# Eight-core transformer and state-space block: one projection ordered earlier, GpSimd's two operations on the low rows given to other engines, and attention's denominators placed three exponentials later

### What does this kernel compute?

```python
h = _L0_tok_ref(x, L0_tok_weight, L0_tok_weighted_sum)            # [4, 512, 256]
h = jnp.concatenate([h, txt], axis=1)                             # [4, 640, 256]
h = h + _L0_attn_ref(_layernorm(h), ...)                          # 16 heads of 16, relative bias
h = h + _L0_ffn_ref(_layernorm(h), ...)                           # spiking MLP, five steps
h = h + _L1_attn_ref(_layernorm(h), ...)                          # state space, below
h = h + _L1_ffn_ref(_layernorm(h), ...)                           # ternary weights

# _L0_attn_ref
scores = jnp.einsum('bhqd,bhkd->bhqk', q, k) * scale + compute_bias(N, N, rel_bias_table)
out = jnp.einsum('bhqk,bhkd->bhqd', jax.nn.softmax(scores, axis=-1), v)

# _L1_attn_ref: x_in [B, 640, 256], 16 states for each of 256 channels
x, z = jnp.split(x_in @ W_in, 2, axis=-1)
proj = x @ W_x                                                    # delta_raw | B_ssm | C_ssm
delta = jax.nn.softplus(delta_raw @ W_dt + b_dt)
dA = jnp.exp(jnp.einsum('bld,dn->bldn', delta, A))
dBx = jnp.einsum('bld,bln->bldn', delta * x, B_ssm)
# step: h = dA_t * h + dBx_t;  y_t = einsum('bdn,bn->bd', h, C_t), over 640 positions
```

### What was edited?

There are four edits. (1) On the odd cores TensorE's order becomes u0, bc, x0, u1, x1, and ScalarE takes u1, its exponential and two of its four squares before the first unit's decay; the second softplus and the product with x1 come two units earlier (at units 4 and 6). (2) The low rows' copy goes from GpSimd to ScalarE and their subtraction to VectorE. (3) In the spiking stage TensorE projects x of the first 512 columns behind the last tile's transpose; ScalarE makes the norm's guess first, leaves two squares until after the last tile's copy, and takes the whole 640 columns of u and of the high part in the next stage. (4) In attention "den" stands three exponentials behind "keep".

```diff
-                            for kind in head.home:
+                            for kind in ("u", "bc"):
                                 head.project(pe, kind, y_ft, carried).then_inc(head_full, 1)
                         pe.wait_ge(after.normed, i + 1)
                         turn(pe, y_tok, i, 2 * n_tiles + i, turns, TWO_BANKS, backwards=place(i) != i)
+                    if carried_tiles:
+                        head.project(pe, "x", y_ft, carried).then_inc(head_full, 1)
...
-                        begin_head()
                         after.guess(act, neurons[-1], neurons[-1][0])
-                        end_head()
+                        act.wait_ge(head_full, 1)
+                        head_step(head.absolute(act, carried))
+                        head_step(head.exponential(act, carried))
+                        square_head(range(2))
                     for i in neurons[-1]:
                         keep_turned(act, i, 2 * n_tiles + i, turns, TWO_BANKS, place(i))
+                    if carried_tiles:
+                        square_head(range(2, len(LOG1P)))
...
-                    tail = [("keep", k // NT, 0), ("den", k // NT, 0)]
+                    tail = [("keep", k // NT, 0), *[None] * DEN_BEHIND, ("den", k // NT, 0)]
...
-    leading, following = (["u0", "bc", "x0", "x1"], ["u1"]) if first_out else (["u0", "bc", "x0", "u1"], [])
+    leading, following = (["u0", "bc", "x0", "u1", "x1"], []) if first_out else (["u0", "bc", "x0", "u1"], [])
...
-    EXP_AT, SOFTPLUS_AT, DX_AT = (1, 6, 8) if first_out else (2, 7, 9)
+    EXP_AT, SOFTPLUS_AT, DX_AT = (1, 4, 6) if first_out else (2, 7, 9)
...
-                act.wait_ge(x_taken, 2)
+                if not first_out:
+                    act.wait_ge(x_taken, 2)
                 act.wait_ge(u_taken, 2)
...
-                    head.keep_u(act, out_cols).then_inc(u_taken, 1)
+                    head.keep_u(act, cols).then_inc(u_taken, 1)
...
-            head.high_bc(act, out_cols).then_inc(bc_high, 1)
+            head.high_bc(act, cols).then_inc(bc_high, 1)
...
-            if not first_out:
-                take_abs(1)
+            act.activation(bc_mid[low, cols], bc_rest[low, cols], ACT.Copy).then_inc(bc_mid_done, 1)
+            take_abs(1)
+            n_early = 2 if first_out else 0
+            if first_out:
+                take_u(1)
+                take_exp(1)
+                take_squares(1, range(n_early))
             keep_b(0)
             for u in range(len(units)):
                 decays(u)
                 if u == 0:
                     if "x1" in leading:
                         take_x(1)
-                    if first_out:
-                        take_abs(1)
-                    take_u(1)
+                    if not first_out:
+                        take_u(1)
...
-                if EXP_AT <= u < EXP_AT + n_sq:
-                    take_squares(1, [u - EXP_AT])
+                if EXP_AT <= u < EXP_AT + n_sq - n_early:
+                    take_squares(1, [u - EXP_AT + n_early])
...
+            def low_of_bc():
+                dve.wait_ge(bc_mid_done, 1)
+                dve.tensor_tensor(bc_parts[low, cols], bc_rest[low, cols], bc_mid[low, cols], ALU.subtract)\
+                   .then_inc(bc_low_in, 1)
...
+                if not c:
+                    low_of_bc()
                 dve.wait_ge(u_taken, c + 1)
...
-            pool.wait_ge(bc_rested, 1)
-            pool.tensor_copy(bc_mid[low, cols], bc_rest[low, cols]).then_inc(bc_mid_done, 1)
-            pool.wait_ge(bc_mid_done, 1)
-            pool.tensor_tensor(bc_parts[low, cols], bc_rest[low, cols], bc_mid[low, cols], ALU.subtract)\
-                .then_inc(bc_low_in, 1)
```

More of the change, by code:

```diff
@@ L762, in _, with square_head @@
                         head_step = Chain(act, head_chain)
[L764 to L768, removed]
-                            head_step.note(head.square(act, i, carried))
[L771 to L776, removed]
+                    def square_head(which):
+                        for i in which:
+                            head_step.note(head.square(act, i, carried))
                     for n, mine in enumerate(neurons):
@@ L975, in attention @@
     SLOTS, LAG = 3, 3
-    SPLIT_AT, LEAD, AHEAD = 1, 3, 3
+    SPLIT_AT, LEAD, AHEAD, DEN_BEHIND = 1, 3, 3, 3
     max_units, tokens = HG * tiles, tiles * P
@@ L1026, in attention @@
             n_exp += 1
-            events += tail[0:1]
+            events += [e for e in tail[0:1] if e]
             tail = tail[1:]
@@ L1937, in _ @@
                         take_x(1)
-                    if first_out:
-                        take_abs(1)
-                    take_u(1)
+                    if not first_out:
+                        take_u(1)
                 keep_b(u + 1)
                 keep_c(u)
-                if u == EXP_AT:
+                if u == EXP_AT and not first_out:
                     take_exp(1)
-                if EXP_AT <= u < EXP_AT + n_sq:
-                    take_squares(1, [u - EXP_AT])
+                if EXP_AT <= u < EXP_AT + n_sq - n_early:
+                    take_squares(1, [u - EXP_AT + n_early])
                 if u == X1_AT and "x1" not in leading:
```

### What did one profiled run look like?

How to read it: one execution, slowest core, us unless ns; L and a number is a source line. 1 busy time by engine, 2 the same in 40 slices (tenths; PEclk the granted TensorE clock), 3 DMA queues, 4 the chain that set the end, 5 groups by cost and what they waited for, 6 DMA issues and landing times. The chain is left out here.

```text
span 357.9 us, 4527 instructions; the slowest of 8 cores (343.8 to 357.9 us)
## 1 busy us (share of the span) xinstructions
PE 264.1 (74%) x1461; PEld 150.6 (42%) x1461; DVE 236.6 (66%) x620; ACT 179.4 (50%) x382; POOL 158.5 (44%) x124
## 2 busy tenths in 40 slices
PE   5798959797998898779797799996564262175282
PEld 1587931243343333333225468883231020164272
DVE  0744449979858787683461866999492789899500
ACT  1022572065676467448691471614826878892020
POOL 6551044007999999980003000000032759996030
PEclk9999995579999899899898999999866555559768
DMA  5899258940005503303000000000100000000000
GB/s 132 281 247 246 104 138 209 223 77 3 1 2 127 65 2 122 158 4 120 1 2 0 0 2 0 1 2 0 30 0 0 0 1 0 0 3 1 0 2 20
DMA packets 14239, 20.80 MB, mean 58 GB/s; under 512 B 6217, under 2 KB 11001, under 8 KB 13698
## 3 DMA queue, kind: packets, MB, share of 16 engines
q1 hardware_dynamic: 13234, 19.13, 21.0%
q10 hardware_dynamic: 976, 1.33, 1.4%
HBM read 18.01 MB, written 2.50 MB: 57 GB/s over the span
## 5 line engine op out<-in xcount | busy, mean ns | idle before, releaser
L1423 DVE CUSTOM_DVE_ANT_0 psum<-psum,bias_q 128x640 f32<-128x640 f32 x80 | 64.9, 843 | 15.9 <-PE psum L240 15.7
L1539 ACT ACTIVATE arena<-psum 128x512 f32<-128x512 f32 x70 | 40.0, 600 | 27.4 <-DVE psum L1445 24.9
L240 PE MATMUL psum<-arena 114*128 114x512 bf16 (+1 forms) x160 | 42.1, 358 | 10.0 <-DMA arena<-qk_dram 3.9
L1445 DVE TENSOR_TENSOR psum<-psum,bias_q 128x256 f32<-128x256 f32 (+3 forms) x73 | 35.0, 498 | 14.6 <-PE psum L1362 13.3
L1702 POOL TENSOR_TENSOR bias_k<-bias_q,arena 128x512 f32<-128x512 f32 x26 | 32.1, 1263 | 18.0 <-ACT bias_q L1912 13.6
L1773 PE MATMUL psum<-arena,picks 96*128 96x128 bf16 (+1 forms) x59 | 15.8, 385 | 30.9 <-ACT bias_q L1912 15.9
L1906 ACT ACTIVATE psum<-arena,a_rep 128x512 f32<-128x512 f32 (+1 forms) x64 | 31.7, 531 | 12.4 <-DVE late L2036 6.8
L1362 PE MATMUL psum<-arena 114*128 114x512 bf16 (+3 forms) x80 | 28.6, 380 | 3.1 <-ACT bias_k L1539 1.9
L2036 DVE CUSTOM_DVE_ANT_0 psum<-psum,bias_k 128x512 f32<-128x512 f32 x32 | 21.9, 705 | 12.3 <-ACT psum L1906 6.4
L2071 POOL MEMSET late<- 128x512 f32 x1 | 0.5, 525 | 61.1 <-POOLq L86 61.1
L240 PEld LDWEIGHTS psum<-arena 114*128 114x128 bf16 x160 | 11.6, 104 | 37.2 <-DVE small L1423 19.1
(11 more groups left out here) (210 smaller groups left out, 603.5 us busy)
## 6 DMA issues: line engine op xcount, KB each, us to landing
bias_q<-strip_dram SPq DMA_DIRECT2D x4, 768.0 KB, 8.7
arena<-in_x SPq DMA_DIRECT2D x4, 512.0 KB, 10.2
arena<-qk_dram SPq DMA_DIRECT2D x12, 160.0 KB
arena<-qk_dram SPq DMA_DIRECT2D x20, 80.0 KB, 2.1
wfc<-in_wfc SPq DMA_DIRECT2D x1, 1024.0 KB, 17.3
wpj<-in_wpj SPq DMA_DIRECT2D x1, 1024.0 KB, 12.4
late<-in_wfc SPq DMA_DIRECT2D x1, 1024.0 KB, 6.1
late<-in_wpj SPq DMA_DIRECT2D x1, 1024.0 KB, 8.1
```

Of the source, the lines that this page charges most:

```text
L240: last = pe.matmul(out[:, a:min(a + 512, n)], lhsT, rhs[:, a:min(a + 512, n)], start=start, stop=stop)
L1423: dve.tensor_tensor_reduce(out=slot(e)[:, 0:L], in0=slot(e)[:, 0:L], in1=bias_q[:, w0:w0 + L], scale=1.0, scalar=LOWEST, op0=ALU.add, op1= ...
L1445: dve.tensor_tensor(ps, ps, left, ALU.add).then_inc(biased, 1)
L1539: act.activation(probs[k % 2 * per_kt + hh], slot(e)[:, 0:BANK], ACT.Exp).then_inc(exp_done, 1)
```

### How fast was the old version?

| | before |
|---|---|
| time, median of 3 runs (lowest to highest) | 362.67 us (359.93 to 363.26) |
| the profiled execution's own time | 360.09 us |
| span of its slowest core (core 1) | 357.9 us |
| odd cores 1, 3, 5, 7 | 357.9, 356.4, 355.7, 355.9 us |
| even cores 0, 2, 4, 6 | 346.7, 343.8, 346.3, 345.4 us |
| busy on core 1: PE, DVE, ACT, POOL | 264.1, 236.6, 179.4, 158.5 us |

### What happened to the run time?

New time over old: 0.9609, so faster.

| | before | after |
|---|---|---|
| time, median (lowest to highest) | 362.77 us (359.93 to 363.26) | 347.96 us (347.47 to 348.74) |
| ratio, 95% interval | | 0.9609 [0.9556, 0.9662] |
| profiled execution's own time | 360.09 us | 347.7 us |
| odd cores 1, 3, 5, 7, spans | 357.9, 356.4, 355.7, 355.9 | 345.6, 342.9, 343.6, 343.6 us |
| even cores 0, 2, 4, 6, spans | 346.7, 343.8, 346.3, 345.4 | 344.1, 344.6, 344.9, 343.3 us |

What follows compares the result with a forecast made beforehand. The prediction took the odd cores, 9 to 14 us behind the even ones, to set the time. It counted 5 us in the state-space stage and 3 us in attention, 8 us off 362.7 us: 354.8 us, range 351 to 359 us.

Steps and rivals of the forecast that it cites:

- The projection ahead of the first image states: Odd cores, start of state-space stage: projecting u1 during the first softplus removes most of 6.4 us of VectorE idle time.
- The second projection's later end: Odd cores, state-space stage: x1 ends about 4.0 us later, holding back B's first spread; about 1 us shows as cost.
- The head of the stage: State-space stage on the odd cores: its later head costs VectorE some 0.5 us.
- The low rows: State-space stage without GpSimd: VectorE's 1.90 us addition falls to about half, paying for its added subtraction; zero in sum.
- Fewer squares between the first units: State-space stage: two squares of 0.79 us leave the first units, worth about 1 us where ScalarE paces them.
- The state-space terms: State-space stage, odd cores: u1's projection, x1's later end, head, squares and low rows together counted as 5 us gained.
- Attention: Attention's denominators: VectorE's 6.2 us and TensorE's 4.4 us of waits over three groups can go; counted as 3 us.
- The way to the other side, 364 us: Late x1, held by x0's copy at low clock, delays first units; denominators displace waits, longer head shows: 364 us.
- The even cores stay well below: Whole kernel: odd cores, 9 to 14 us behind the even ones, set the time; even cores stay well below.

### Why was the prediction right in direction and wrong in size?

**The main cause.** Two removals of waits from the odd cores' chain made the time fall, about 6 us each by the traces. Attention's denominators, moved alone, took attention from 133.8 to 128.0 us and the time from 359.6 to 355.9 us; about half of what attention gained, by an estimate below, is TensorE's clock, which fell less often there. With the second half's projection and copies alone put back where they were, the kernel took 355.9 us, against 347.8 us on the same chip for a kernel that keeps them ahead and has only the low rows back on GpSimd. No kernel had the new order with the old place of the denominators, so that the two don't depend on each other is not shown.

**The projection ahead of the first image states: the step held, most of 6.4 us forecast, 6.0 us measured.** ScalarE's queue had u1's copies between the first two decays, and u1 was projected late; VectorE idled 4.64 and 1.76 us. After, the first and the third reduction lie 1.8 us apart and not 7.8. Part of this is the clock: in the kernel with the old order put back, u1 took 4.47 us in one core and 2.33 in the others, and the first two reductions were 5.86 and 3.76 us apart; before, with 3.8 to 4.0 us, they were 5.3 us apart. So some 1.5 us of the 6.0 come from the projection at full clock, an estimate; and the new order is not what gave it that clock, as three cores with the old order had it too. The Trainium skill, "TensorE: Matmul & The Clock Gate", section "What's actually happening", lists two rates of the clock gate, a half and a full one, 1.2 and 2.4 GHz. The traces agree: a projection of eight matmuls of 512 columns that takes 2.33 us at granted clock 1.00 takes 4.47 us at 0.50, and 4.00 us where the clock rose on the way (0.58 on average). The same page, section "Architectural detail: the array is 16× 32×32, not 1× 128×128", says that ScalarE's and VectorE's queues are strictly first in, first out; that agrees with the 4.33 us in which ScalarE stood at u1's copy with the second decay behind it.

**The second projection's later end: forecast as a cost of 1 us, measured as 0 to 0.5 us.** x1 ended later in the order but ran at full clock, 2.43 us where it took 4.36 to 4.51 us before. From the first softplus step to the first reduction it took 10.5 us before and after; with the old order alone put back it took 10.0 us.

**The head of the stage: forecast 0.5 us, 1.6 us between the two traces.** The first softplus step came 7.2 us after the last spiking operation before and 8.7 us after; ScalarE's first work on u now stands behind the norm's guess. With the head alone put back it was 7.5 us, but the kernel with only the denominators moved, which has the old head too, took 8.3 us, and the other kernels with the new head 8.1 to 8.3 us. So the 1.6 us are in part the spread between executions.

**The low rows: forecast as an even trade, and they are one.** VectorE's addition fell from 1.90 to 0.82 us and VectorE got a subtraction of 0.82 us. With the rows back on GpSimd the time was 347.8 us. The Trainium skill, "GPSIMD Engine Reference", section "Specifications", names VectorE instructions with two SBUF inputs among those that contend with GpSimd for the SBUF interfaces. The addition of two tiles in SBUF, 1.90 us beside a GpSimd instruction of 1.85 us and 0.82 us without one, agrees.

**Fewer squares between the first units: forecast 1 us, measured 1.4 us** (third to last carried reduction 37.6 to 36.1 us; the second softplus and the product, which moved two units ahead with the squares, are in this figure). The state-space terms sum to 5.9 us against the 5 that the prediction counted; its own terms, 6.4 + 1 - 1 - 0.5, also make 5.9, and it gave no size for what it took off.

**Attention: forecast 3 us, measured 6.0 us. This is the term that was mis-sized.** The forecast counted the waits for the denominators, 6.2 us of VectorE's over three groups, at half, because a bubble in coupled engines partly moves, and it put what TensorE's falls of clock cost at nothing. That second step is the one that failed. (It took TensorE's waits over three groups for 4.4 us; they were 1.34, 2.14 and 2.06 us, 5.5 in sum, as the last group's is the short one, 0.92 us.) The windows of core 3 from the 26th exponential to the 51st, to the 76th and to the 100th, kernel before:

```profile
107.11:136.66 29.55, 24.79 (x208) 10.46 (x206) 24.69 (x64) 17.78 (x30) 28.57 (x14) 1.00 0.31 58
136.66:165.48 28.82, 23.34 (x189) 9.37 (x192) 17.81 (x48) 17.37 (x31) 19.71 (x11) 0.94 0.37 125
165.48:181.22 15.74, 13.29 (x122) 4.40 (x114) 9.54 (x22) 13.58 (x30) 0.33 (x1) 1.00 0.01 2
```

and of after:

```profile
107.52:136.26 28.74, 24.72 (x208) 10.66 (x206) 24.66 (x64) 17.77 (x30) 27.84 (x13) 1.00 0.33 59
136.26:161.44 25.18, 22.02 (x189) 9.27 (x192) 17.93 (x48) 17.05 (x31) 20.45 (x12) 1.00 0.38 129
161.44:176.66 15.22, 13.12 (x122) 4.42 (x114) 9.39 (x22) 13.53 (x30) 0.33 (x1) 1.00 0.07 26
```

Each line is start and end, length, the busy us of PE, PEld (weight loads), DVE, ACT and POOL with their instructions, and the granted clock. Where the clock is 1.00 in both, the stretches shrink by 0.8 and 0.5 us. The middle one shrinks by 3.6 us (3.4 us on average over the four cores), and there the clock was 0.94. A kernel with the denominators six exponentials behind had a fall in that stretch in one core of four, and took 27.65 us with it and 26.12 without, so a fall costs 1.5 us. What is left for the waits there is about 2 us, an estimate. In sum (0.8 + 2 + 0.5) some 3.3 us are the waits or the order of work, near the forecast's 3, and the rest of the 6.0, about 2.7 us, is TensorE's clock. Counted from the falls it is the same: one cost 1.1 us in the first of these stretches (30.6 against 29.5 us before) and about 1.5 us in the other two, so nine of them over four cores, against one after, make 2.8 us.

In the kernel before, 9 of the 12 such stretches of the odd cores have a clock of 0.90 or 0.94; in the changed kernel 1 of 12 has, in the one with the denominators alone moved 1 of 12, and in all seven kernels with the denominators later 6 of 84. So on the odd cores it is the denominators' later place that made the falls rare. Between 8 us forecast and 14.8 us measured lie some 6.8 us: attention's 3.0, the state-space terms' 0.9, some 0.7 us in the other phases, and 2.3 us between the spans of the traces and the medians. Attention alone would have left the time at 351.8 us, just inside the range; with the rest it fell below it.

What TensorE did before its clock fell is seen at the second denominator of core 3, kernel before, in windows around it:

```profile
136.70:140.00 3.30, 3.14 (x29) 1.08 (x28) 2.49 (x9) 1.71 (x3) 3.21 (x2) 1.00 0.91 283
140.00:144.00 4.00, 1.86 (x17) 1.23 (x14) 1.82 (x6) 2.28 (x4) 3.92 (x2) 1.00 0.97 328
144.00:147.40 3.40, 2.99 (x12) 0.48 (x11) 2.71 (x7) 1.20 (x2) 3.23 (x3) 0.52 0.21 77
```

and in its timeline:

```profile
142.90 0.74 PE L1390 MATMUL psum<-ident,arena 128*128 128x128 f32 x5 [2.14 <-ACT arena L1524]
...
143.68 0.28 DVE L1450 RECIPROCAL small<-psum 128x20 f32<-128x20 f32 x1 [2.14 <-PE psum L1390]
```

TensorE waited 2.14 us for the sums' copy, was busy 1.86 of 4.00 us, and worked on at about half the clock (0.52). In the changed kernel's same stretch TensorE does exponentials' work in that place, is busy 2.81 of 4.00 us (138.3 to 142.3 us) and keeps 1.00. That the wait by itself lowers the clock is not shown. With the denominators one exponential behind, TensorE waited 1.90 us at the third of them in all four odd cores, and the clock fell behind it in two cores and not in the other two; windows of core 7 and of core 3:

```profile
162.00:166.00 4.00, 2.10 (x23) 1.02 (x20) 1.66 (x4) 3.93 (x12) 0.33 (x1) 1.00 0.07 25
166.00:169.40 3.40, 3.40 (x33) 1.17 (x34) 2.36 (x6) 1.70 (x4) 0.00 (x0) 1.00 0.00 0
...
163.00:167.00 4.00, 2.10 (x21) 1.09 (x20) 1.72 (x5) 3.97 (x9) 0.33 (x1) 1.00 0.00 2
167.60:171.00 3.40, 3.40 (x24) 1.01 (x16) 1.68 (x5) 1.21 (x3) 0.00 (x0) 0.50 0.00 0
```

On the even cores the waits count for little beside the clock. There, too, moving the denominators alone took 4.4 us of TensorE's waits away, yet in cores 2, 4 and 6, whose mean clock in attention stayed at 0.888, attention took 106.1, 107.0 and 106.8 us, and 105.9, 107.0 and 106.9 us before. In core 0 the clock rose from 0.863 to 0.917 and attention fell from 109.1 to 103.1 us. Why the odd cores gained 3.3 us at like clock and these nothing stays open.

**The way to the other side, 364 us, didn't come:** it wanted x1 at the low clock holding the first units back, and x1 ran at full clock.

**"The even cores stay well below": fell.** Before, they ended 9 to 14 us ahead; after, all eight spans lie between 342.9 and 345.6 us, and in one of the changed kernel's four executions an even core ended last. With the old head put back, the time of the traced execution, 351.2 us, was set by an even core, while the odd cores averaged 342.3 us. The whole gap was used up.

**What is left open.** The spans account for 12.5 us, the profiled executions' own times for 12.4, the medians for 14.8. The spread is the kernel before's: 359.9 to 363.3 us beside the changed kernel's 347.5 to 348.7, and 358.7 to 364.3 us and more in the two comparisons after it, where three kernels close to the changed one were 11.8 to 12.4 us faster. Spans and clocks are on record for those later executions. In its three of 362.6 to 363.9 us one odd core alone took 361.0 to 362.2 us at a granted clock of 0.824 to 0.827, and the others 352 to 358 us at 0.835 to 0.865. So clock falls that come in some executions and not in others make such times; that they made the 362.8 us of the first comparison fits, but its executions' spans are not on record. What of attention's 3.3 us at like clock is the waits, and what the order in which the three PSUM slots are taken again, which changes with the denominators' place, stays open too: with 3.4 us of TensorE's waits left, attention was 0.4 us longer than with none.

### What carries over to other kernels?

An in-order engine that waits for another's copy in the middle of a pipeline is best given two or three items of the next work first: one item of distance took nearly the whole gain here, six no more than three. Where a TensorE wait stands in a busy pipeline, ask also what the following stretch would cost at half clock (1.5 us a fall here), and look at the granted clock of that stretch and not of the whole kernel (0.850 before and 0.849 after on core 1). When cores have different work, the time can't fall below what the next core takes: here the gap was 9 to 14 us and it was all taken.

### What did the runs show of the hardware?

- One fall of TensorE's granted clock cost 1.5 us of a 26 us stretch of attention whose engines wait for each other (27.65 against 26.12 us, clock 0.94 against 1.00), with VectorE's and ScalarE's busy time the same to 0.01 us.
- VectorE's wait for its denominators was not time of the chain one for one: with 2.9 us of it left (one exponential behind), attention took 128.5 us against 127.8 with almost none.
- A TensorE wait of 1.90 us was followed by a fall of the clock in two cores and by none in two others of the same execution, with TensorE busy 2.10 of the 4.00 us in either.
- The same projection took 2.33 us in three cores (granted clock 1.00) and 4.47 us in the fourth (0.50) of the same execution, and the hole behind it differed by the same 2.1 us.
- A stage that nothing was changed in took 65.9 us at clock 0.91 in one core and 64.1 us at 0.97 in another of the same execution, for the same 47.5 us of VectorE's work (spiking, with the denominators alone moved), so part of a gain made before it can be lost there.
